# A two-layer recurrent kernel: extra matmuls in TensorE's pauses, compressed values at later steps, an output gate from tanh alone

### Which function is being tuned?

```python
def reference(...):
    x = L0_attn_x
    xn = _layernorm(x, axis=-1)
    s = _L0_attn_ref(xn, L0_attn_W)                 # linear attention
    g = _silu(_L0_ffn_ref(xn, gate, w0, w1, wo))    # top-2 of 64 experts
    x = x + s * g
    xn = _layernorm(x, axis=-1)
    s = _L1_attn_ref(xn, ...)
    g = _silu(_L1_ffn_ref(xn, weight, aux_weight1, aux_weight2, bias))
    return x + s * g

def _L1_attn_ref(x, ...):                           # 16 heads of 8
    q, k, v = rope(x @ Wq), rope(x @ Wk), x @ Wv
    ck, cv = weighted sums of (k + pe), (v + pe) over blocks of 16 tokens
    out_comp = masked_softmax(q ck^T) cv            # 128 compressed blocks
    out_sel  = masked_softmax(q ks^T) vs            # 8 tokens of each of the 2 best blocks
    out_win  = masked_softmax(q k^T, last 32) v
    g = softmax(x @ Wg + bg)
    return (g0 * out_comp + g1 * out_sel + g2 * out_win) @ Wo + bo

def _L1_ffn_ref(x, weight, aux_weight1, aux_weight2, bias):
    return tanh(x @ weight @ aux_weight1 @ aux_weight2 + bias)
```

### What does the change do?

1. TensorE gets extra matmuls of 128x128 whose results nobody reads: 20 of zeros at the start, 4 ahead of the ranks, 6, 5 and 3 between the experts and the projections, 4 ahead of the attention, and 2, 2, 1, 1, 1, 1, 1, 1 in its steps 0 to 7.
2. The compressed values `cv` are made at steps 2, 11, 23, 39 and 55 in place of 2 to 6.
3. silu(g) becomes 0.5 * g * (1 + tanh(g / 2)). ScalarE takes both tanh of each quarter at steps 1 to 8, and VectorE multiplies at steps 3, 5, 7 and 9. ScalarE's one-element Silu ahead of the attention and its Exp after step 0 go, and one Exp is put between the last Silu of layer 0's gate and the copy of the transposed tokens.
4. Masked keys are kept in 2 forms in place of 4 (`kw`, and `kc2` for `kc4`), so ScalarE makes 8 and 2 copies in place of 16 and 4.
5. The zero rows go out from ScalarE's queue, and SyncE's loads behind the tokens and the first constants wait until they have landed. The placing of the first tokens comes ahead of a quarter of the normalization on VectorE.

```diff
--- before.py
+++ after.py
@@ -52,8 +52,9 @@
 NEG = -1e30
 EXP_LAG, PT_LAG = 2, 3
 VW_HALF = NSUB // 4
-CV_STEPS = (2, 3, 4, 5, 6)
-
+CV_STEPS = (2, 11, 23, 39, 55)
+
+GATE_STEPS = (1, 3, 5, 7)
 PV_AT, NORM_AT, TURN_AT, OUT_AT, END_AT = 8, 12, 15, 16, 17
 TAIL = END_AT + 1
 TR = 2 * SPT
...
@@ -216,9 +217,9 @@
         xsel = carve([P, 4, 32])
         q2 = carve([P, S])
         k2 = carve([P, S])
-        kw = carve([P, HG, 32 + S])
+        kw = carve([P, 2, 32 + S])
         kc = carve([P, KCW])
-        kc4 = carve([P, HG, KCW])
+        kc2 = carve([P, 2, KCW])
         cv = carve([P, NKB, HG, 2, 4, VR])
 
         scw = HG * (KCW + WIN)
@@ -240,6 +241,7 @@
         atT = carve([P, 2, D])
         yo = carve([P, 2, 2, D])
         base = carve([P, D])
+        halves = carve([P, 2, GW])
         selt = rt.rearrange("p a b c -> p (a b c)")[:, 0:NSUB * SELN].rearrange("p (s k) -> p s k", k=SELN)
 
         psum = ctx.enter_context(nc.psum_tensor("psum", [P, 8, 512], F32))
...
@@ -330,13 +333,11 @@
         def _(sp):
             for g in range(NG):
                 sp.dma_start(x[:, g * G:(g + 1) * G, :], x_v[:, g * G:(g + 1) * G, :]).then_inc(x_in_s[g], 16)
-            sp.dma_start(cst[:, P:C_QP], c_f32[:, P:C_QP]).then_inc(cst_in, 16)
-
+                if g == 0:
+                    sp.dma_start(cst[:, P:C_QP], c_f32[:, P:C_QP]).then_inc(cst_in, 16)
+
+            sp.wait_ge(xs_init, 16)
             sp.dma_start(wqkv[:, 0:3 * D], W0).then_inc(w0_in, 16)
-            sp.wait_ge(zrows_set, 2)
-            sp.dma_start(xs.rearrange("(p a n) r -> p a (n r)", p=P, n=ZR),
-                         zrows.rearrange("p n r -> p (n r)").unsqueeze(1).to_broadcast([P, E * CAP // (P * ZR), ZR * ROW])
-                         ).then_inc(xs_init, 16)
             sp.dma_start(cst[:, C_QP:], c_f32[:, C_QP:]).then_inc(cst2_in, 16)
 
             def load_weights(slot, e):
...
@@ -579,7 +581,7 @@
             for s in range(NSUB + TAIL):
                 if s < NSUB:
                     subtract(s)
-                if s == SPT:
+                if s == 3 * SPT:
                     last_base()
 
                 if s % SPT == NORM_AT % SPT and 0 <= (s - NORM_AT) // SPT < NT - 1:
@@ -596,6 +598,10 @@
 
             act.wait_ge(zrow_set, 1)
             act.activation(warm[:, :], zrow[:, 0:1], ACT.Exp).then_inc(act_c, 1)
+            act.wait_ge(zrows_set, 2)
+            act.dma_start(xs.rearrange("(p a n) r -> p a (n r)", p=P, n=ZR),
+                          zrows.rearrange("p n r -> p (n r)").unsqueeze(1).to_broadcast([P, E * CAP // (P * ZR), ZR * ROW])
+                          ).then_inc(xs_init, 16)
 
             def norm(g, sem_inv, sem_xn, rows):
 
...
@@ -735,6 +741,7 @@
             gate_silu(2)
             norm2(0)
             gate_silu(3)
+            act.activation(warm[:, :], bias[:, 0, 0:1], ACT.Exp).then_inc(act_c, 1)
             tokens2_T(0)
             norm2(1)
             tokens2_T(1)
@@ -746,8 +753,8 @@
             for g in range(1, NG):
                 masked_keys(g)
             act.wait_ge(kc_set, 2)
-            for h in range(HG):
-                act.activation(kc4[:, h, SELN:SELN + NBLK], kc[:, SELN:SELN + NBLK], ACT.Copy, scale=hm[:, h:h + 1]).then_inc(kc4_set, 1)
+            for h in range(2):
+                act.activation(kc2[:, h, SELN:SELN + NBLK], kc[:, SELN:SELN + NBLK], ACT.Copy, scale=hm[:, h:h + 1]).then_inc(kc2_set, 1)
             def spread_q(i, a):
 
                 if i >= 2:
@@ -755,7 +762,6 @@
                 act.activation(q4[:, i % 2, :, a, :], q2[:, i * P:(i + 1) * P].rearrange("p (s q) -> p s q", s=SPT),
                                ACT.Copy, scale=q4m[:, a:a + 1]).then_inc(q4_set, 1)
 
-            act.activation(warm[:, :], bias[:, 0, 0:1], ACT.Silu).then_inc(act_c, 1)
             act.wait_ge(rope_set, 2 * NG)
             act.wait_ge(cst2_in, 16)
             for a in range(4):
@@ -764,14 +770,14 @@
                 act.wait_ge(f_set, g + 1)
                 act.activation(s0[:, g * G:(g + 1) * G, :], s0[:, g * G:(g + 1) * G, :], ACT.Tanh).then_inc(tanh_set, 1)
 
-            def gate_outer(lo, hi):
-
-                act.wait_ge(tanh_set, hi)
-                act.activation(s0[:, lo * G:hi * G, :], s0[:, lo * G:hi * G, :], ACT.Silu).then_inc(fgate_set, 1)
-
-            for g in range(NG - 1):
-                gate_tanh(g)
-            gate_outer(0, NG - 1)
+            def gate_half(g):
+
+                act.wait_ge(tanh_set, g + 1)
+                if g >= 2:
+                    act.wait_ge(fgate_set, g - 1)
+                act.activation(halves[:, g % 2, :].rearrange("p (t d) -> p t d", t=G), s0[:, g * G:(g + 1) * G, :], ACT.Tanh,
+                               scale=0.5).then_inc(half_set, 1)
+
 
             def take_scores(s):
 
@@ -797,11 +803,10 @@
             for s in range(NSUB + TAIL):
                 if s < NSUB:
                     take_scores(s)
-                if s == 0:
-
-                    gate_tanh(NG - 1)
-                    gate_outer(NG - 1, NG)
-                    act.activation(warm[:, :], bias[:, 0, 0:1], ACT.Exp).then_inc(act_c, 1)
+                if s in GATE_STEPS:
+                    gate_tanh(GATE_STEPS.index(s))
+                if s - 1 in GATE_STEPS:
+                    gate_half(GATE_STEPS.index(s - 1))
                 if s == 6:
                     act.wait_ge(g_sub, 1)
                     act.activation(gsm[:, 1, :, :], gsm[:, 0, :, :], ACT.Exp).then_inc(g_exp, 1)
@@ -902,8 +907,8 @@
             dve.tensor_copy(bfc[:, 1, :], cst[:, C_TRI:C_TRI + P]).then_inc(consts_bf, 1)
             dve.memset(bfc[:, 2, :], 1.0).then_inc(consts_bf, 1)
             choose(0)
+            place(0)
             inverse(NG - 1, rstd_set, inv_set, xnv_set, rows1)
-            place(0)
             for g in range(1, NG):
                 choose(g)
                 place(g)
...
@@ -1178,9 +1183,16 @@
 
                 i = NT - 1
                 dve.wait_ge(o_mm, NT)
-                link(dve.tensor_tensor(s0[:, i, :], psum[:, out_banks(i)[1], 0:D], s0[:, i, :], ALU.mult))
+                link(dve.scalar_tensor_tensor(out=s0[:, i, :], in0=psum[:, out_banks(i)[1], 0:D], scalar=0.5, in1=s0[:, i, :],
+                                              op0=ALU.mult, op1=ALU.mult))
                 dve.wait_ge(base_set, 1)
                 dve.tensor_tensor(base[:, :], s0[:, i, :], base[:, :], ALU.add).then_inc(last_out_set, 1)
+
+            def output_gate(g):
+
+                dve.wait_ge(half_set, g + 1)
+                dve.scalar_tensor_tensor(out=s0[:, g * G:(g + 1) * G, :], in0=halves[:, g % 2, :].rearrange("p (t d) -> p t d", t=G),
+                                         scalar=1.0, in1=s0[:, g * G:(g + 1) * G, :], op0=ALU.add, op1=ALU.mult).then_inc(fgate_set, 1)
 
             def finish(i):
 
@@ -1189,8 +1201,9 @@
                     dve.wait_ge(out_set, i - 1)
                 dve.tensor_tensor(yo[:, i % 2, 0, :], psum[:, out_banks(i)[1], 0:D], bias[:, 0, :], ALU.add).then_inc(o_rd, 1)
                 dve.wait_ge(o_rd, i + 1)
-                dve.wait_ge(fgate_set, 2)
-                dve.tensor_tensor(yo[:, i % 2, 0, :], yo[:, i % 2, 0, :], s0[:, i, :], ALU.mult).then_inc(gated_set, 1)
+                dve.wait_ge(fgate_set, NG)
+                dve.scalar_tensor_tensor(out=yo[:, i % 2, 0, :], in0=yo[:, i % 2, 0, :], scalar=0.5, in1=s0[:, i, :], op0=ALU.mult,
+                                         op1=ALU.mult).then_inc(gated_set, 1)
 
             for s in range(NSUB + TAIL):
                 if s < NSUB:
@@ -1199,6 +1212,8 @@
                     values_gates(3)
                 if s in CV_STEPS:
                     compressed_values(CV_STEPS.index(s))
+                if s - 2 in GATE_STEPS:
+                    output_gate(GATE_STEPS.index(s - 2))
                 if s == 2:
                     selected_mask(SPT, NSUB)
                 if s == 4:
@@ -1224,6 +1239,11 @@
             def mm(out, lhsT, rhs, start=True, stop=True):
                 return pe.matmul(out, lhsT, rhs, start=start, stop=stop, skip_group_check=True)
 
+            def keep_warm(bank, n):
+
+                for _ in range(n):
+                    mm(psum[:, bank, 0:P], ident, ident)
+
             def turn_tokens(g, ready, ready_v, mm_sem, cp_sem, rows):
 
                 pe.wait_ge(ident_in, 16)
@@ -1280,10 +1300,14 @@
                     ins.then_inc(kv_mm, 1)
 
             rows1 = lambda t: xr[:, t, 0, 0:D]
+            pe.wait_ge(zrow_set, 1)
+            for _ in range(20):
+                mm(psum[:, 6, 0:P], zrow[:, 0:P], zrow[:, 0:P])
             turn_tokens(0, xn_set, xnv_set, xt_mm, xt_cp, rows1)
             logits(0)
             turn_tokens(1, xn_set, xnv_set, xt_mm, xt_cp, rows1)
             logits(1)
+            keep_warm(6, 4)
             for g in range(NG):
                 ranks(g)
                 if g + 2 < NG:
@@ -1391,10 +1415,15 @@
 
 
             last = psum[:, 3 + NG - 1, :]
```

(45 more changed lines are left out.)

### What does the profiler show before the change?

How to read it: one execution, slowest core, us unless ns; L and a number is a source line. 1 busy time by engine, 2 the same in 40 slices (tenths; PEclk the granted TensorE clock), 3 DMA queues, 4 the chain that set the end, 5 groups by cost and what they waited for, 6 DMA issues and landing times.

```text
span 373.7 us, 12654 instructions
## 1 busy us (share of the span) xinstructions
PE 290.3 (78%) x4683; PEld 247.0 (66%) x4683; DVE 250.9 (67%) x730; ACT 204.1 (55%) x446; POOL 259.1 (69%) x403
## 2 busy tenths in 40 slices
PE   1778496899999999960599799687977978877570
PEld 0655375899999999960245688566766856665560
DVE  6885633333333333412988968999999999999951
ACT  2513536254444545431238867778876987887400
POOL 4277778666656566676679366799988988899720
PEclk9999989699999999995579969989897998999695
DMA  8999772269999999517100125600000000000000
GB/s 263 371 356 361 182 276 80 58 195 273 288 315 326 314 339 325 151 26 195 39 0 0 9 22 41 47 4 20 11 11 11 11 10 11 11 11 11 11 11 21
DMA packets 82331, 46.86 MB, mean 125 GB/s; under 512 B 38638, under 2 KB 80149, under 8 KB 82017
## 3 DMA queue, kind: packets, MB, share of 16 engines
q1 hardware_dynamic: 78912, 41.75, 40.0%
q0 software_dynamic: 3072, 4.25, 3.6%
q10 hardware_dynamic: 288, 0.10, 0.1%
HBM read 36.01 MB, written 10.58 MB: 125 GB/s over the span
## 4 chain that ended last, share of the span: by engine, by line
PE 30%; POOL 23%; DVE 15%; issue 15%; DMA 10%; SPq 2%; ACT 1%; POOLq 1%; DVEq 0%; ACTq 0%
PE psum L1225 28%; POOL rope L554 10%; DVE arena L1142 7%; POOL xs_rows L437 6%; DMA xs_rows<-arena 4%; DVE arena L1150 3%; POOL yt_rows L464 3%; DMA arena<-xs_rows 2%; DMA yt_rows<-arena 2%; POOL arena L554 2%; PE psum L1343 2%; DMA arena<-yt_rows 1%; POOL arena L568 1%; POOL arena L571 1%; SPq L403 1%
## 5 line engine op out<-in xcount | busy, mean ns | idle before, releaser
L1225 PE MATMUL psum<-arena 128*32 128x36 f32 (+9 forms) x3978 | 219.3, 250 | 22.6 <-DVE arena L1150 11.0
L1225 PEld LDWEIGHTS psum<-arena 128*32 128x32 f32 (+3 forms) x3978 | 195.9, 149 | 40.8 <-issue 17.5
L554 POOL TENSOR_TENSOR rope<-rope,arena 128x64 f32<-128x64 f32 x156 | 82.0, 556 | 13.1 <-DVE arena L1142 11.7
L464 POOL DMA_INDIRECT yt_rows<-arena x64 | 60.3, 942 | 37.0 <-issue 20.1
L948 DVE TENSOR_TENSOR arena<-arena,psum 128x224 f32<-128x224 f32 x64 | 24.9, 389 | 59.7 <-ACT arena L679 54.9
L1142 DVE TENSOR_REDUCE arena<-rope 128x4 f32<-128x64 f32 x156 | 47.4, 357 | 3.4 <-ACT rope L782 3.4
L679 ACT ACTIVATE arena<-psum 128x224 f32<-128x224 f32 x64 | 22.9, 357 | 48.2 <-PE psum L1225 45.3
L782 ACT ACTIVATE rope<-psum 128x512 f32<-128x512 f32 (+4 forms) x52 | 36.4, 701 | 20.7 <-DVE arena L1150 12.6
L437 POOL DMA_INDIRECT xs_rows<-arena x32 | 32.5, 1015 | 17.0 <-issue 9.1
L1150 DVE STREAM_TRANSPOSE arena<-rope 128x512 f32<-128x512 f32 (+4 forms) x52 | 43.2, 831 | 0.0
L788 ACT ACTIVATE rope<-rope 128x512 f32<-128x512 f32 (+4 forms) x52 | 38.0, 731 | 5.3 <-POOL rope L554 4.8
(11 more groups left out here) (164 smaller groups left out, 379.1 us busy)
## 6 DMA issues: line engine op xcount, KB each, us to landing
arena<-in_L_ffn_w_dram SPq DMA_DIRECT2D x64, 256.0 KB, 4.5
arena<-in_L_ffn_wo_dram SPq DMA_DIRECT2D x32, 256.0 KB, 5.4
xs_rows<-arena SPq DMA_DIRECT2D x1, 3640.0 KB, 14.5
arena<-xs_rows SPq DMA_DIRECT2D x16, 227.5 KB, 4.8
rope<-in_c_rope_dram SPq DMA_DIRECT2D x1, 2048.0 KB, 9.2
arena<-yt_rows SPq DMA_DIRECT2D x8, 256.0 KB, 4.5
x<-in_L_attn_x_dram SPq DMA_DIRECT2D x4, 256.0 KB, 4.3
yt_rows<-arena POOLq DMA_INDIRECT x64
```

The lines of the kernel that those rows point to most:

```text
L464: pool.indirect_dma_start(yt[:, :], bass.IndirectOffsetOnAxis(ap=xg.bitcast(I32)[0:CAP, b, u % QB, D:D + 1], axis=0), ysb[0:CAP, u, :], No ...
L554: pool.tensor_tensor(sl[:, :, lo:hi], sl[:, :, lo:hi], mx[:, s % SR, b, :].unsqueeze(2).to_broadcast([P, HG, hi - lo]), ALU.subtract).then ...
L1225: return pe.matmul(out, lhsT, rhs, start=start, stop=stop, skip_group_check=True)
```

### What were the times without the change?

| | |
|---|---|
| time, median of 3 (lowest to highest) | 384.82 us (378.11 to 386.53) |
| the profiled execution | 375.57 us, span 373.7 us |
| busy PE / DVE / ACT / POOL | 290.3 / 250.9 / 204.1 / 259.1 us |
| mean granted TensorE clock | 0.903 |
| DMA | 46.86 MB, mean 125 GB/s |

### Faster or slower?

Slower: a run takes 0.87% more time than it did.

| | |
|---|---|
| time, median of 20 (lowest to highest) | 381.22 us (377.53 to 384.81) |
| the kernel before, median of 20 | 377.91 us (374.50 to 386.53) |
| ratio to the kernel before | 1.0087, 95% interval 1.0060 to 1.0115 |
| the profiled execution | 384.81 us, span 383.0 us |
| busy PE / DVE / ACT / POOL | 302.2 / 252.7 / 199.4 / 261.6 us |

The change makes the kernel 0.9% slower, about 3.3 us.

A forecast was written before the change was run, and what follows sets the result against it. It took GpSimd's scatters to bound the start, TensorE the attention's first steps and a full VectorE later. With the start counted as 0, 384.8 - 1.3 - 2.5 gave 381 us, between 372 and 387.

The forecast's parts named there:

- the start: Ahead of the experts, 32 GpSimd scatters: about 1 us gained, which four extra matmuls may take back; counted as 0.
- The placing of the first tokens moved forward: At the start: placing the first tokens sooner, with zero rows landing some us earlier, gains about 1 us.
- The projections at full clock: After the experts: extra matmuls raise TensorE's clock for the first projections, 3.78 us for four records; gains 1.5 to 2 us.
- The table load: On ScalarE ahead of the tokens' copy: loading Exp's table costs some 0.5 us, leaving 1.3 us gained there.
- The first steps of the attention: TensorE-bound, 215 to 229 us: moving four compressed values and a better clock gain 2.5 us; VectorE becomes the bound.

### Why was the prediction wrong?

The forecast was 3.8 us faster; the kernel came out 3.3 us slower (ratio 1.0087, interval 1.0060 to 1.0115). That the forecast's 381 us and the measured 381.2 us agree is luck: the 381 was counted down from 384.8 us, a median of three runs of the kernel before, which takes 377.9 us by the median of 20.

**The main cause, and the step that failed: the start was counted as 0, and it costs 5 us.** The forecast reasoned that holding back the weight loads would only land the zero rows sooner. It looked at what the zero rows would be rid of and not at what they would now run into. They go out from ScalarE's queue at 2.94 us, 1 us earlier than before, while a load of constants set among the tokens moves the last token load from 2.33 to 2.79 us, where its issue takes until 3.30 us. That load of 256 KB then took 12.0 us to land (none of the four took over 4.8 us before), beside 3640 KB of zero rows, which took 13.8 us. In three more traces with this order of the first transfers it took 12.7 to 13.0 us. The last quarter's statistics began at 14.8 us in place of 9.2 us, VectorE does the choice of experts behind them in its fixed order, and the first of 32 scatters in a row started at 23.6 us in place of 19.4 us. The experts began 4.7 us later. With the first transfers put back in the changed kernel (the zero rows on SyncE's queue behind tokens and constants, no load held back) the ratio was 0.9953 (0.9915 to 0.9992), 1.3% or 5 us below that of the changed kernel; with the new first transfers alone in the kernel before it was 1.0186 (1.0095 to 1.0277).

**Which part of it.** The zero rows on the second queue alone, with the tokens' loads issued ahead of them, left the statistics at 8.9 us and the ratio at 1.0026 (0.9970 to 1.0083). The changed kernel with its zero rows sent only when the tokens had landed had the statistics at 8.8 us and a ratio of 1.0010 (0.9965 to 1.0056), though the constants still stood among the tokens and the other loads were still held back. So the harm needs the early zero rows together with at least one of the other two edits. That it is the crossing, the big transfer issued by the time of the last token load, and that the constants cause it, is read from the issue times and was not tried by itself. The Trainium skill, "DMA: Bandwidth & Descriptors", section "Queues, rings and completion order", says that each DMA engine takes turns between its queues a whole packet at a time, and that SyncE's and ScalarE's queues use the same DMA engines. The traces agree that a second queue gives no DMA of its own (12.0 us for the late load); they do not show the turns of one engine, so why the tokens got so little of the time beside the zero rows stays open.

**The placing of the first tokens moved forward gave nothing.** In the kernel with the first transfers put back the first destinations were made at 16.5 us (18.0 before), but the first scatter waited for the zero rows, which land at 18.3 us, and started at 19.3 us (19.4 before).

**The projections at full clock: right in mechanism and size.** The forecast was that extra matmuls in the pauses ahead of the first projections raise their clock, worth 1.5 to 2 us. The four first records took 1.99 us in place of 3.78, and the stretch from first projection to first scores fell from 26.4 to 24.2 us with the first transfers put back. Without the extra matmuls, the rest of the change in place, the 3.78 us came back. The Trainium skill, "TensorE: Matmul & The Clock Gate", section "What's actually happening", says that throttled is the default and that activity releases the throttle; here the trace agrees, from half clock (1.2 GHz) to full (2.4 GHz). At the start of the same kernel it does not: with the first transfers put back TensorE was busy 9.3 of the 10 us from 20 to 30 us and was granted 0.50 of its clock (last section).

**The table load cost about the 0.5 us that were forecast, net.** The change makes ScalarE load the table of Exp ahead of its copy of the transposed tokens. The chain of waits there, before and then with the first transfers put back (its pieces "issue", of at most 0.24 us, are left out):

```profile
184.43 0.89 ACT arena L604 x2
185.56 1.10 PE psum L1235 x4
186.68 0.61 ACT arena L724
187.33 3.78 PE psum L1225 x4
```

```profile
185.69 0.88 ACT arena L608 x2
186.57 0.48 ACT arena L722
187.07 1.28 ACT L742
188.37 0.20 ACT warm L742
188.57 0.49 ACT arena L728
189.11 1.99 PE psum L1238 x4
```

TensorE's transposes were done at 187.3 us, 0.2 us into the load, so for the rest of it the load sets the copy. From the first of these pieces to the first projection 2.9 us became 3.4 us. In the two other traces without the load the transposes took 0.64 us in place of 1.10 and this stretch 2.4 us, so the load by itself costs up to 1.0 us. The whole stretch from first read-back to first projection grew by 0.9 us, from 17.4 to 18.3 us; the other 0.4 us lie ahead of the load, where the last read-back took 5.8 us to land in place of 5.1.

**The first steps of the attention: right in mechanism, the net gain over-sized.** The forecast gained 2.5 us from moving four of the five compressed values out of them and from a better clock. TensorE did stop being the bound of the first 14 us: in the changed kernel its clock was 1.00, its busy time fell from 13.9 to 11.8 us, and VectorE's rose from 9.9 to 12.2 us. With the first transfers put back the seventh transpose of VectorE began 20.9 us after the first scores, against 22.9 us before, and the last one 141.2 us after them, against 142.4 us. So 2.0 us are gained early and 1.2 us are left. VectorE is busy 19.7 of 20 us through later stretches, where every added piece of work counts; from the first scores to its last transpose it had 137.0 us of work, against 135.9 us before. With the compressed values put back at steps 2 to 6 the same stretch took 143.4 us, by single traces 1.5 us more than in the changed kernel and 2.2 us more than with the first transfers put back.

**About 1 us went in the tail.** From the last transpose to the end the four kernels with extra matmuls took 18.3 to 19.7 us. Of the four without them three took 17.6 us, the one with all the rest of the change among them, and one 18.0 us. These are the windows of 6 us from 6 us after the last transpose, of the kernel before and of the one with the first transfers put back:

```profile
362.08:368.08 6.00, 1.91 (x8) 1.09 (x8) 3.13 (x11) 0.73 (x3) 0.82 (x2) 0.82 0.11 34
```

```profile
360.42:366.42 6.00, 3.54 (x39) 2.20 (x33) 3.48 (x11) 0.83 (x3) 0.82 (x2) 0.61 0.08 25
```

The granted clock (sixth value behind the length) is 0.82 against 0.61, and 39 matmul records against 8 are left there. The loss goes with the extra matmuls, though the last of them runs at step 7 of 64; why the last values and the clock come so is not isolated.

So the sum of the parts outside the start, forecast at 3.8 us, measured 1.8 us by the times (ratio 0.9953; its interval allows 0.3 to 3.2 us) and 0.7 us by the two traces (373.0 against 373.7 us), and the start took 5 us.

### What carries over to other kernels?

Moving a big transfer to a second queue starts it sooner, and at the DMA engines it meets all that is issued beside it: look up which small loads stand at the head of the longest chain, and let the big one go behind them. Issued 0.1 us behind the last of them, on the other queue, it held none up here; issued while the last was being issued (with constants among the small loads and the later loads held back), that one landed 7 us and more later. A wait until they had landed, which sent 3.6 MB of zero rows 4 us later, brought the chain's first scatter 4 us forward. Matmuls that fill a pause ahead of a dense stretch pay where that stretch is on the path (1.8 us here), and a table load that is moved off the main stage has to land in a gap of the chain there, not in the chain.

### What did the runs show of the hardware that was not expected?

Extra matmuls early were followed by a lower clock later. In the kernel with the first transfers put back TensorE was busy 7.9 of the first 10 us, and was granted 0.85 of its clock from 10 to 20 us and 0.50 from 20 to 30 us, though it was busy 9.3 of those 10 us. The kernel before, busy 1.1 of the first 10 us, had 1.00 in both stretches:

```profile
0.00:10.00 10.00, 1.09 (x4) 0.74 (x5) 6.86 (x37) 3.10 (x6) 4.55 (x16) 1.00 0.85 277
10.00:20.00 10.00, 8.12 (x42) 7.20 (x42) 8.89 (x55) 5.00 (x13) 2.12 (x4) 1.00 1.02 364
20.00:30.00 10.00, 8.15 (x46) 6.33 (x47) 6.93 (x34) 1.14 (x3) 7.71 (x8) 1.00 1.09 355
```

The changed kernel shows it too (0.65 and 0.50), and without its extra matmuls, all else the same, it had 1.00 in both stretches. It cost nothing here: with the first transfers put back the scattered rows were first read at 63.0 us, 62.7 us before, since the scatters set the end of that stage. What makes the clock fall there was not tried.
